# Softmax attention inside a whole transformer program: results kept transposed, output tiles projected inside the last steps, keys stored and loaded in halves

**Profiler page.** How to read it: one execution, slowest core, us unless ns; L and a number is a source line. 1 busy time by engine, 2 the same in 40 slices (tenths; PEclk the granted TensorE clock), 3 DMA queues, 4 the chain that set the end, 5 groups by cost and what they waited for, 6 DMA issues and landing times.

```text
span 1390.5 us, 32207 instructions
## 1 busy us (share of the span) xinstructions
PE 1265.3 (91%) x13816; PEld 666.9 (48%) x13816; DVE 1039.9 (75%) x2225; ACT 703.9 (51%) x929; POOL 220.4 (16%) x269
## 2 busy tenths in 40 slices
PE   4989889989998589598999999999999999999977
PEld 3444578754446355273444444444344444444254
DVE  6555652673656768699999998999889999997074
ACT  3222011232220233645777777777767777777932
POOL 0341010015110138442000000000000000000012
PEclk9999999999999799699999999999999999999998
DMA  9589136042984002721000040000400000000011
GB/s 319 199 316 377 82 110 261 1 126 62 393 330 144 1 1 94 170 40 15 14 6 11 13 59 14 4 13 14 58 14 3 13 14 14 14 2 2 2 61 62
DMA packets 48783, 119.80 MB, mean 86 GB/s; under 512 B 12444, under 2 KB 41214, under 8 KB 44286
## 3 DMA queue, kind: packets, MB, share of 16 engines
q1 hardware_dynamic: 47108, 112.55, 24.5%
q0 software_dynamic: 1536, 5.24, 1.3%
HBM read 103.92 MB, written 13.65 MB: 85 GB/s over the span
## 4 chain that ended last, share of the span: by engine, by line
PE 78%; DVE 12%; issue 3%; ACT 3%; DMA 2%; POOL 1%; SPq 0%; DVEq 0%; ACTq 0%; POOLq 0%
PE psum L1351 16%; PE psum L1414 15%; PE psum L1390 15%; PE psum L442 5%; PE psum L557 5%; PE psum L458 3%; DVE area L1609 3%; PE psum L502 3%; PE psum L1023 2%; PE psum L524 2%; PE psum L841 2%; DVE xn L205 1%; ACT area L1536 1%; PE psum L263 1%; PE psum L428 1%
## 5 line engine op out<-in xcount | busy, mean ns | idle before, releaser
L1609 DVE TENSOR_REDUCE area<-psum 128x1 f32<-128x512 f32 x1024 | 646.0, 685 | 54.8 <-PE psum L1351 43.3
L1536 ACT ACTIVATE area<-psum 128x1024 f32<-128x1024 f32 x512 | 497.3, 1022 | 178.0 <-PE psum L1390 177.1
L1351 PE MATMUL psum<-area 96*32 96x512 bf16 (+1 forms) x3856 | 376.9, 383 | 20.4 <-DVE area L1609 8.7
L1390 PE MATMUL psum<-area 99*32 99x512 bf16 x4096 | 319.9, 381 | 2.7 <-ACT area L1536 2.7
L1414 PE MATMUL psum<-area 128*32 128x512 f32 x2048 | 267.4, 594 | 1.7 <-issue 1.7
L1351 PEld LDWEIGHTS psum<-area 96*32 96x32 bf16 (+1 forms) x3856 | 115.9, 96 | 182.9 <-issue 65.4
L1390 PEld LDWEIGHTS psum<-area 99*32 99x32 bf16 x4096 | 115.4, 97 | 163.2 <-issue 71.7
L1732 POOL TENSOR_TENSOR area<-area 128x16 f32<-128x16 f32 x16 | 3.5, 216 | 604.7 <-DVE area L1630 604.7
L1414 PEld LDWEIGHTS psum<-area 128*32 128x32 f32 x2048 | 67.0, 111 | 58.2 <-issue 13.4
L252 ACT COPY xnT<-psum 128x512 f32<-128x512 f32 x48 | 27.8, 586 | 128.1 <-PE psum L263 126.7
L442 PE MATMUL psum<-xnT,area 128*128 128x512 f32 (+1 forms) x192 | 87.8, 607 | 0.4 <-ACT area L576 0.4
(11 more groups left out here) (226 smaller groups left out, 1349.6 us busy)
## 6 DMA issues: line engine op xcount, KB each, us to landing
area<-in_expert_rows SPq DMA_DIRECT2D x32, 2176.0 KB, 10.0
area<-q_parts SPq DMA_DIRECT2D x96, 64.0 KB, 2.3
area<-k_parts SPq DMA_DIRECT2D x24, 256.0 KB, 9.0
dispatch_table<-xn SPq DMA_DIRECT2D x2, 2048.0 KB, 9.3
area<-in_L_ffn_switch_w SPq DMA_DIRECT2D x16, 256.0 KB, 4.2
k_parts<-area SPq DMA_DIRECT2D x8, 384.0 KB, 3.3
q_parts<-area SPq DMA_DIRECT2D x6, 384.0 KB, 12.9
x_res<-in_L_attn_x SPq DMA_DIRECT2D x4, 512.0 KB, 5.8
```

Source lines behind the costliest of these rows:

```text
L1351: ins = nc.tensor.matmul(bank[5 + (b + j) % 3][r:r + width, :], QS[b][0:STACK, h, qt * P + r:qt * P + r + width], KS[keys % 2][0:STACK, h, ...
L1390: ins = nc.tensor.matmul(bank[h][r:r + VW, :], KS[g % 2][0:STACK_M, h, kt * P + r:kt * P + r + VW], QS[b][0:STACK_M, h, :], start=True, st ...
L1536: nc.scalar.activation(PT[kt % 4][:, 2 * pair:2 * pair + 2, :], psum[:, 2 * pair * 512:(2 * pair + 2) * 512].rearrange("p (h n) -> p h n", ...
L1609: nc.vector.tensor_reduce(mx[r][:, j // 4, j % 4:j % 4 + 1], bank[5 + (r + j) % 3], AX_X, ALU.max).then_inc(s["mxd"], 1)
```

**Timings so far.**

| | us |
|---|---|
| median of three runs | 1391.15 |
| the profiled execution | 1392.27 |
| its span | 1390.5 |

**Computes.**

```python
q = hidden_states @ Wq.T;  k = hidden_states @ Wk.T;  v = hidden_states @ Wv.T   # [2048, 256]
q = q * cos + rotate_half(q) * sin;  k = k * cos + rotate_half(k) * sin
q, k, v = split_heads(q), split_heads(k), split_heads(v)                          # 16 heads of 16
k_feat = elu(k) + 1.0;  q_feat = elu(q) + 1.0
memory = einsum('bhsd,bhse->bhde', k_feat, v);  norm_term = k_feat.sum(axis=2)
mem_out = einsum('bhsd,bhde->bhse', q_feat, memory) / einsum('bhsd,bhd->bhs', q_feat, norm_term)[..., None]
attn = einsum('bhqk,bhkd->bhqd', softmax(q @ k.T * scale, axis=-1), v)
g = sigmoid(gate)                                                                 # one per head
combined = g * mem_out + (1.0 - g) * attn
return combined.transpose(0, 2, 1, 3).reshape(B, S, H) @ Wo.T                      # added to x
```

**Patch.** Five things are done in the fifth layer. (1) The blocks are split in the order query 0, keys 0 to 3, queries 1 to 3. The first head group's keys are loaded in two halves, each once two key chunks are stored, and the maxima of step 0 run through the first half of the keys before the second. Three of VectorE's residue passes move among the first maxima. (2) The values' columns are laid out so that the product of probabilities and values comes out in the place where the transposed result is kept; `comb` is now [feature, token]. The transposes of each step, the second copy and the 32 transposes at the end are gone. (3) The denominators of a step are fetched by four small transfers, inverted on VectorE (in the middle of a step's maxima), scaled on GpSimd, stored, and spread back over partitions by four loads; GpSimd multiplies and adds 128x512 tiles. The memory term does the same once with larger transfers. Its product is 10 entries instead of 16. (4) The first product with the values in a step waits for the copy of the sums before it, which ScalarE makes after the first exponential of the third key tile. (5) Output tiles 0 to 3 are projected in step 14, tiles 4 to 11 in step 15; only the last four come after it, with their denominators by a matmul and VectorE.

```diff
+SPLITS = [(0, 0)] + [(1, b) for b in range(BLOCKS)] + [(0, b) for b in range(1, BLOCKS)]
+PBUFS = BLOCKS + 1
+DVE_THIRDS, POOL_THIRDS = (0, 2, 3, 4), (1, 5, 6, 7)
+THIRDS_BEHIND = {2: (0,), 4: (2,), 6: (3, 4)}
+KEYS_AT = 16
+RECALL_AT = 58
+SHARES_AT = 44
...
-            for n in range(BLOCKS):
-                store_parts(n, s["kd"])
-            store_parts(BLOCKS, s["qd0"])
-            e.wait_ge(s["kd"], 16 * CHUNKS * BLOCKS)
-            e.wait_ge(s["qd0"], 16 * CHUNKS)
+            store_parts(0)
+            e.wait_ge(s["kd"], 16 * CHUNKS)
             load_queries(0)
-            load_keys(0)
-            for n in range(PBUFS, SPLITS):
-                store_parts(n, s["qd"])
-
-            e.wait_ge(s["qd"], 16 * CHUNKS * (BLOCKS - 1))
+            for half in range(2):
+                store_parts(1 + 2 * half)
+                store_parts(2 + 2 * half)
+                e.wait_ge(s["kd"], 16 * CHUNKS * (3 + 2 * half))
+                if half == 1:
+                    e.wait_ge(s_k[0], 96)
+                load_keys(0, half * TOKENS // 2, (half + 1) * TOKENS // 2)
+            store_parts(5)
+            e.dma_start(KS[0][STACK:STACK_M].rearrange("r h n -> r (h n)"), a["ones_rows"]).then_inc(s["keyones"], 16)
+            store_parts(6)
+            store_parts(7)
+            e.wait_ge(s["kd"], 16 * CHUNKS * N)
+
             e.wait_ge(s["va"], TILES)
-            for ks in KS:
-                e.dma_start(ks[STACK:STACK_M].rearrange("r h n -> r (h n)"), a["ones_rows"]).then_inc(s["keyones"], 16)
             load_queries(1)
             load_queries(2)
-            e.wait_ge(s["mem"], 1)
+            e.dma_start(KS[1][STACK:STACK_M].rearrange("r h n -> r (h n)"), a["ones_rows"]).then_inc(s["keyones"], 16)
+            load_keys(1)
             e.dma_start(wo, a["Wo_T"].rearrange("(k p) e -> p k e", p=P)).then_inc(s["wo"], 16)
-            load_keys(1)
+            e.dma_start(sum_rows, a["sum_rows"]).then_inc(s["wo"], 16)
             store_max(0, 0)
+
+            e.wait_ge(s["comb"], 10)
+            for i in range(2):
+                for u in range(4):
+                    e.dma_start(cd2[:, 4 * i + u, :], rows_d[32 * u:32 * u + 8, i, :]).then_inc(s["cd"], 16)
+            e.wait_ge(s["rdo"], 1)
+            for i in range(2):
+                for u in range(4):
+                    ch, blk = u // 2, 2 * i + u % 2
+                    e.dma_start(recall_dram[8 * ch:8 * ch + 8, blk * BLOCK:(blk + 1) * BLOCK].rearrange("h (q n) -> h q n", q=16),
+                                cd2[:, 4 * i + u, :]).then_inc(s["rdst"], 16)
+            e.wait_ge(s["rdst"], 16 * 8)
+            for ch in range(CHUNKS):
+                e.dma_start(spread[:, ch, :], recall_dram[8 * ch:8 * ch + 8].rearrange("h (o n) -> h o n", o=1)
+                            .to_broadcast([8, HD, TOKENS])).then_inc(s["rdl"], 16)
+
+            def gather_sums(st):
+
+                odd = st // BLOCKS % 2
+                e.wait_ge(s["raw"], st + 1)
+                for h in range(HPG):
+                    row = VW * h + (0 if odd else HD)
+                    e.dma_start(cden[VW * h:VW * (h + 1), :], raw[row:row + 1, :]).then_inc(s["cd"], 16)
+
+            def spread_shares(st):
+
+                odd = st // BLOCKS % 2
+                e.wait_ge(s["rdo"], st + 2)
+                e.dma_start(share_dram.rearrange("h (q n) -> h q n", n=16), cden).then_inc(s["rdst"], 16)
+                e.wait_ge(s["rdst"], 16 * 8 + 16 * (st + 1))
+                for h in range(HPG):
+                    lo = VW * h + (HD if odd else 0)
+                    e.dma_start(share[odd][lo:lo + HD, :], share_dram[h:h + 1, :].to_broadcast([HD, BLOCK])).then_inc(s["rdl"], 16)
+
             for st in range(STEPS - 1):
                 store_max((st + 1) % 3, st + 1)
+                gather_sums(st)
                 if st + 3 < STEPS:
                     e.wait_ge(s["pv"], (st + 1) * 16)
                     load_queries(st + 3)
                     if st % BLOCKS == BLOCKS - 1 and st // BLOCKS + 2 < HGROUPS:
                         load_keys(st // BLOCKS + 2)
+                spread_shares(st)
...
-                h, qt, kc = j // 16, j // 4 % 4, j % 4
+                h, qt, kc = j % 16 // 4, j % 4, j // 16
                 keys = m // BLOCKS
                 if j == 0:
                     e.wait_ge(s_q[b], 96 * (m // 3 + 1))
-                    e.wait_ge(s_k[keys % 2], 96 * (keys // 2 + 1))
+                    if keys > 0:
+                        e.wait_ge(s_k[keys % 2], 96 * (keys // 2 + (1 if keys % 2 == 0 else 0) + 1))
+                if m == 0 and j % 32 == 0:
+                    e.wait_ge(s_k[0], 96 * (j // 32 + 1))
                 if j == EARLY and m > 0:
...
+            def project(t, halves_of=(0, 1)):
+
+                if t % 4 == 0 and 0 in halves_of:
+                    e.wait_ge(s["wo"], 32)
+                    if t < TILES - 4:
+                        e.wait_ge(s["used"], 1 + STEPS - BLOCKS + t // 4 + 1)
+                if t == 0:
+                    e.wait_ge(s["mxd"], STEPS * 64)
+                if t >= TILES - 4:
+                    e.wait_ge(s["last"], t - TILES + 5)
+                if t >= 2 and 0 in halves_of:
+                    e.wait_ge(s["out"], t - 1)
+                for ch in halves_of:
+                    ins = nc.tensor.matmul(bank[6 + t % 2][:, 0:DIM], comb[:, ch, t * P:(t + 1) * P], wo[:, ch], start=(ch == 0), stop=(ch == 1))
+                if 1 in halves_of:
+                    ins.then_inc(s["pj"], 1)
...
-                    if kt < 2:
-                        if not first:
-                            weighted_values((st - 1) // BLOCKS, TILES - 2 + kt)
-                        maxima(1)
-                    elif kt == 2:
-                        if not first:
-                            rows_of_sums(st - 1)
-                        maxima(1)
-                    elif kt == 3:
-                        maxima(1)
-                        e.wait_ge(s["rawT"], st + 1)
-                        weighted_values(g, 0)
-                        weighted_values(g, 1)
-                    else:
-                        weighted_values(g, kt - 2)
-                        maxima(1)
-
-            def weighted_values(g, kt):
-
+                        if pair == (0 if st == STEPS - 1 else 1):
+                            if kt >= 2:
+                                weighted_values(g, kt - 2, st)
+                            elif not first:
+                                weighted_values((st - 1) // BLOCKS, TILES - 2 + kt, st - 1)
+                    maxima(1)
+                    if st == STEPS - 2 and kt >= TILES - 4:
+                        project(kt - (TILES - 4))
+                    elif st == STEPS - 1:
+                        project(4 + kt // 2, (kt % 2,))
+
+            def weighted_values(g, kt, st):
+
+                if kt == 0 and st > 0:
+                    e.wait_ge(s["raw"], st)
                 for h in range(HPG):
-                    ins = nc.tensor.matmul(bank[4][VW * h:VW * (h + 1), :], va[:, kt, HPG * g + h, :],
+                    ins = nc.tensor.matmul(bank[4][VW * h:VW * (h + 1), :], va[:, kt, 8 * (g // 2) + 2 * h + g % 2, :],
                                            PT[kt % 4][:, h, :], start=(kt == 0), stop=(kt == TILES - 1))
                 ins.then_inc(s["pv"], 1)
...
+            e.wait_ge(s["raw"], STEPS)
+            for i in range(4):
+                nc.tensor.matmul(bank[i][:, 0:P], sum_rows, raw[:, i * P:(i + 1) * P], start=True, stop=True).then_inc(s["sden"], 1)
+            for t in range(TILES - 4, TILES):
+                project(t)
...
+            def sums(st):
+                e.wait_ge(s["pv"], st * 16 + 16)
+                if st > 0:
+                    e.wait_ge(s["used"], 1 + st)
+                nc.scalar.copy(raw, bank[4][:]).then_inc(s["raw"], 1)
...
+                        if kt == 2 and pair == 0 and not first:
+                            sums(st - 1)
...
+            for n in range(N):
+                rotated(n)
+                for third in THIRDS_BEHIND.get(n, ()):
+                    third_part(third)
+                if 1 <= n < N - 2:
                     residue(n - 1)
...
             def denominators(st):
 
-                v.wait_ge(s["rawT"], st + 2)
-                if st > 0:
-                    v.wait_ge(s["used"], st)
-                nc.vector.reciprocal(rden, rawT.rearrange("p (i n) -> p i n", n=VW)[:, :, HD]).then_inc(s["rden"], 1)
+                v.wait_ge(s["cd"], 16 * 8 + 64 * (st + 1))
+                nc.vector.reciprocal(cden, cden).then_inc(s["rden"], 1)
+
+            def recall_denominators():
+
+                v.wait_ge(s["cd"], 16 * 8)
+                nc.vector.reciprocal(cd2, cd2).then_inc(s["rden"], 1)
 
             def turn(m, r):
-                maxima(m, range(EARLY if r else 0, 64), r % 3)
+                maxima(m, range(EARLY, SHARES_AT), r % 3)
                 if r >= 2:
                     denominators(m - 2)
```

(131 more changed lines are left out.)

262 lines of the change are left out of this document (112 added, 150 removed).

**Effect.** Run time went up by 1.4%.

The kernel became slower: 1411.28 us (median of four runs, 1408.82 to 1412.73) against 1391.64 us before (four runs on the same chips). The ratio is 1.0139, 95% interval 1.0123 to 1.0155. The span of the profiled execution grew from 1390.5 to 1409.2 us.

The account below looks back on a forecast made before the run. The prediction took the way through DRAM to bound the layer's start and VectorE the steps; 1391 minus 20 (start), minus 7 (end), plus 3 (tiles in the last two steps), steps 0, gave 1367 us, range 1357 to 1378.

Parts of the forecast that it names:

- the gain of 20 us at the start of the layer: Ahead of the steps: the keys' way through DRAM leaves the chain, 25 us earlier, about 5 back, net about 20.
- late transfers as the strongest way to the slower side: Each step: a late denominators' chain of gather, store and spread stalls products about 2 us in fifteen steps, giving 1397 us.
- the first maximum at 551 us: Start of the layer: the first maximum can start when the last rotation is done, 551 us instead of 576.25.
- only about 5 us come back: Among the first maxima: three residue passes on a full VectorE, each costing more than 1.14 us, take back about 5 us.
- The steps: Fifteen steps: VectorE sets the pace with 64 maxima in 42.0 us; net change 0, give or take 5 us.
- taking four transposes off TensorE: Each step: removing 0.66 us from TensorE buys little, since VectorE sets the pace.
- the new wait for the copy of the sums: Each step: holds TensorE by perhaps 0.7 us and eats what the removed transposes give.
- the forecast that tiles put into the last two steps cost only 3 us: Steps 14 and 15: twelve tiles cost 2 us and 3 us, less about 2 for GpSimd's last combination; plus 3 in the sum.
- as forecast (7): After the last sums: four tiles instead of 16, some 14 us instead of 21, so 7 us less.
- a little room for TensorE: Step 15: held by ScalarE with a little room, while projected tiles cost about 0.9 us of TensorE each.
- 4 gained expected net: End of the layer: 7 us less in the tail, 3 us more for the tiles in steps 14 and 15.

Follow-up runs that it names:

- the one with the three edits: Changed kernel with the 12 KB store ahead of the two large loads, memory-term products behind every second tile of maxima, and key features made sooner: 1393.25 us, ratio 1.0013.

**Why the prediction was wrong.**

The prediction was 1367 us (1357 to 1378), 24 us faster than before, and the kernel took 1411.28, 20 us slower. Its stretches were the right ones; the sizes of two were wrong, and one transfer was left out. The step that failed by most is the gain of 20 us at the start of the layer: it was a loss of 6.

**The main cause that the kernel is slower than before, 10 of the 20 us, is a small transfer behind two large ones.** The memory term's shares are spread by two loads of 1,024 KB that are issued 7 us before the 12 KB store of step 1's maxima, in the same queue. The small store took 12.14 us, the interval from the maxima row of step 1 to that of step 2 went from 43.06 to 52.98 us, and with the small store issued first it took 2.25 us, the interval fell to 44.58 and the kernel to 1403.82 us. The prediction had named late transfers as the strongest way to the slower side, but it had looked at the small per-step chain of gather, store and spread, which is not late: the ordinary step is 0.12 us shorter than before. It never asked what else stands in the queue ahead of the row of maxima, which is made at the end of a step and which every score of the next one waits for. The Trainium skill, "DMA: Bandwidth & Descriptors", section "Two DMAs through the same engine are not ordered", says that within one queue of one DMA engine the descriptors start in order but are pipelined. The trace agrees: the store's packets began 10.6 us after its issue, when those of the loads were nearly through, and it took 12.14 us behind the loads against 2.25 us ahead of them.

**The start of the layer was to give 20 us and cost 6.** The prediction put the first maximum at 551 us; it came at 559.4 on TensorE (576.25 before), so 17 us sooner instead of 25 (and 1.9 of the 17 lie ahead of the layer). Between 540 and 557 us VectorE and GpSimd slow each other down, and the last rotation, which the first maximum waits for, ended at 559.3. That was about a third of the error of 26 us. The larger part is the step that only about 5 us come back behind the first maximum, for three residue passes on a full VectorE. From the first maximum to the first row of maxima it took 51.9 us before and 72.9 after, and VectorE was not full: it was idle for 15.8 us of them against 2.0 before. The two kernels, and the one with the three edits, in this stretch (columns: us, TensorE matmul, weight load, VectorE, ScalarE, GpSimd, clock, DMA share, GB/s):

```profile
576.87:628.75 51.88, 42.66 (x231) 28.13 (x230) 49.87 (x79) 25.06 (x64) 22.70 (x17) 0.82 0.41 84
560.38:633.31 72.93, 51.49 (x197) 26.93 (x198) 57.12 (x83) 37.18 (x58) 34.61 (x26) 0.72 0.43 85
560.33:622.37 62.04, 44.22 (x198) 24.21 (x198) 55.67 (x84) 35.64 (x55) 34.03 (x26) 0.81 0.53 102
```

Two things are shown by runs. The memory term in ten products of 512 columns behind ten tiles in a row makes TensorE give a tile only every 1.08 us where VectorE needs 0.65; behind every second tile instead, the way from the layer's first projection to the first row of maxima was 5.2 us shorter (the kernel took 1407.07 us). The key features came late, behind three residues and with three tiles between them, and held ScalarE's exponentials, GpSimd's query features and with them TensorE; made sooner, the same way was 6.0 us shorter (1408.28 us). Both together gave 10.9 of the 21 us. The residues, the third, were moved from where VectorE waited to where it is needed; they were in the sum at about 5 us. Two of them stand behind the first maximum, they took 3.7 us, and VectorE waited another 2.9 us for ScalarE ahead of them. That makes 6.5 us, read from the trace and not from a run; some 3.6 us of the 21 stay open. Undoing the early load alone put the first maximum 8.7 us later and the row 4.1 us later, with the kernel at 1418.48 us: half of an early start reaches the steps.

**The steps were judged rightly.** VectorE sets their pace at 0.65 us a tile of maxima, so taking four transposes off TensorE was to bring next to nothing, and the new wait for the copy of the sums (0.7 us a step) only to eat what it gives. The ordinary step went from 43.05 to 42.94 us, while TensorE waited 7.2 us in all for that copy over the first fourteen of its fifteen times, 0.5 us each.

**At the end, the forecast that tiles put into the last two steps cost only 3 us failed.** With four tiles left after the last sums the tail is 7.7 us shorter, as forecast (7). But the twelve tiles put into the last two steps cost 11.3 us there (10.4 from the maxima row of step 15 on, 0.9 before it), not 3. The prediction had noted that ScalarE held the last step with a little room for TensorE, and had 0.9 us for a tile, which is what a tile takes behind the steps (0.89). The room was smaller: TensorE's part of a key tile is 1.84 us of 1.975, and half a tile of projection adds 0.63 us inside the step. TensorE then became the limit, at 2.47 us a key tile, and in one of the sixteen it waited 1.6 us more for the copy of the sums; the two key tiles ahead of them, with a whole tile each, took 2.90 us. With the projections taken out of the steps and put behind them the kernel took 1412.47 us, the same: the placement moves the work and saves nothing.

Together: the queue 10 us, the start of the layer 26 us (20 expected, 6 lost) and the end 8 us (4 gained expected net, 3.6 lost) make 44 us, the distance from 1367 to 1411. Against the kernel before, the loss is the queue's 10 us, the start's 6 and the end's 3.6; the other stretches of the trace give 1.2 back. With the small store first, the products of the memory term spread out and the features made sooner, the kernel takes 1393.25 us, a ratio of 1.0013 (0.9995 to 1.0031) to the kernel before. In its trace (of a run of 1388.43 us) the change then gains 4.5 us ahead of the first row of maxima (107.31 us against 111.78) and 2.5 us from there to the third (85.91 against 88.41); 4.0 us go again up to the row of step 15 (4.7 us more in steps 4 and 8, 0.9 in step 14, less what the ordinary steps gain), and 2.4 us at the end of the layer.

**What to carry to other kernels.**

Before a large transfer is added, list what else is issued in its queue behind it and who waits for that; a store of a few kilobytes that every step needs goes first, or the large one is issued where a whole step lies ahead of it. An earlier start is worth only what the chain behind it can take up: follow the second and third engine (here features, exponentials, query features) and the new shape of the interleaved products, not only the engine that was busiest. Work put into a step counts as free only up to the slack of that step: here the last step had 0.13 us for each key tile on TensorE, and got 0.63.

**What the runs showed of the hardware.**

In these rows elementwise passes of VectorE and GpSimd whose operands all lie in SBUF do not overlap. Timeline of the changed kernel, 544 to 563 us:

```profile
549.99 1.21 DVE L1648 SCALAR_TENSOR_TENSOR xn<-area,xn 128x1024 f32<-128x1024 f32 x1
...
550.14 2.19 POOL L1778 TENSOR_TENSOR area<-area 128x512 f32<-128x512 f32 x1 [1.33 <-DVE area L1639]
...
552.29 1.27 POOL L1779 TENSOR_TENSOR area<-area 128x512 f32<-128x512 f32 x1
...
553.67 2.18 POOL L1778 TENSOR_TENSOR area<-area 128x512 f32<-128x512 f32 x1
554.65 2.28 DVE L1653 TENSOR_TENSOR xn<-xn 128x1024 bf16<-128x1024 f32 x1
```

The one that starts first keeps its time, the other is stretched to about the end of the first plus its own: VectorE's pass took 1.21 us when it began 0.15 us ahead of GpSimd, whose instruction then took 2.19 us, where the next one of the same shape took 1.27 beside VectorE's reading of PSUM; VectorE's took 2.28 us when it began inside GpSimd's. The Trainium skill, "Trainium Architecture — The Big Picture", section "What this means for kernel authors", has VectorE and GpSimd share a port pair under an exclusive lock; these rows agree. The reductions out of PSUM keep their 0.69 us beside GpSimd's work (592 to 594 us).

Steps 4 and 8, where keys of a later group are loaded, took 45.4 to 50.3 us in all kernels instead of 43, and this term alone moves by 3 us between kernels that do not differ there. TensorE stands idle in them with no releaser in the profile. Step 4 of the kernel before, then of the changed one:

```profile
834.88 0.62 PE L1414 MATMUL psum<-area 128*32 128x512 f32 x1 [1.69 <-issue]
```

```profile
852.56 0.61 PE L1485 MATMUL psum<-area 99*32 99x512 bf16 x7 [3.10 <-issue]
```

The packets of the queue that the profile calls "instruction" go with these gaps. In ordinary steps one of 16 KB comes every 7.6 to 9.6 us. During the load of 1.9 to 2.0 MB in steps 4 and 8 the next one is late, 16.2 to 19.5 us after the one before it (in the changed kernel at 849.49 us, to 851.26, after one at 831.70), and in all sixteen cases, two in each of the eight traces, TensorE goes on 1.2 to 1.5 us after that packet ends. So TensorE probably runs out of instructions while the large load holds up their transfer; no run isolates this.
